# Attention and expert block on one core: when the products with the probabilities are issued, four quarters of the queries together or two and two

## The chip, the core and the metric

The kernel runs on one core of a Trainium2 chip. Time is device microseconds (us) of one execution. The kernel before takes 964.51 us, the median of three runs (964.04 to 965.43). Five engines work side by side: TensorE (PE, matrix products), VectorE (DVE), ScalarE (ACT), GpSimd (POOL) and SyncE (SP, which issues DMAs). Each runs its own list of instructions in order and waits for the others on semaphores.

## The reference

A block with adaptive layer norms: attention with 16 heads of 8 channels over 4 sequences of 1024 positions, and then a mixture of 8 experts of which each position takes two.

```python
h = _layernorm(x) * (1 + ca) + sa
q, k, v = (split into 16 heads of 8) h @ Wq.T + bq, h @ Wk.T + bk, h @ Wv.T + bv
scores = jnp.einsum('bhqd,bhkd->bhqk', q, k) / math.sqrt(D_K)
attn = jax.nn.softmax(scores, axis=-1)
out = jnp.einsum('bhqk,bhkd->bhqd', attn, v)
x = x + ga * (out @ Wo.T + bo)
h = _layernorm(x) * (1 + cb) + sb
x = x + gb * (top two of 8 experts of h, weighted)      # each expert 128 -> 512 -> 128
```

All of it is float32 in the reference. The change concerns only `einsum('bhqk,bhkd->bhqd')`, the product of the probabilities with the values.

## The kernel before

It has three stages. The first (to about 80 us) normalises, projects to queries, keys and values, and sends queries and keys out to DRAM, each split into three bf16 parts. The third (from about 746 us) runs the experts. The change lies in the second, attention, which takes the 64 pairs of a sequence and a head ("heads" from here on, n = 0 to 63) one after the other.

A head has 1024 keys and 1024 queries. The keys are taken in 8 steps of 128 (kt), so attention has 512 steps. In each step TensorE does this:

- Two **score products** (`scores`, L1641), one for each half of the queries: 128 keys by 512 queries, with 51 rows of contraction (8 channels in six combinations of bf16 parts, and three rows that subtract each query's maximum). ScalarE then takes the exponential of each (L959) and writes `probs`.
- Two **products for the maxima** (`scores_for_max`, L1630) of head n + 2: 128 queries by 512 keys, with 48 rows. VectorE reduces the two together to one maximum for each query (`reduce_max`, L1131). A head's operands lie in partitions 0 to 50 or 64 to 114, by its slot (`rows_of`), so a score product and the one for the maxima that follows it use different halves of the array's rows. One such pair is called a score pair here.
- Four **products with the probabilities** (`pv`, L1655), which belong to the step two steps back: the stationary operand is 128 keys by 32 columns of values in float32 (`v_stage`: 16 columns for each of two heads that share a bank), the moving one a quarter of the queries, 128 keys by 256 queries in float32. Quarter j goes to PSUM partitions 32j to 32j + 31 of bank 7, so each quarter uses another strip of 32 of the array's columns. A float32 product shows as two MATMUL records in the trace, so one call of `pv` has eight.

The order on TensorE is written out by hand in the loop over n, kt and half at L1752: score pair of half 0, score pair of half 1, then the four products of the step two back. Some places take more work: the tables `score_extra` and `max_extra` put transposes and small products of other parts ahead of a score product, among them `transpose_shift` (L1664, each head, at half 0 of kt = 3), `transpose_out` (L1674, every second head, at half 1 of kt = 4) and, for each of the first three sequences, the output's turn and projection, the columns, the router and the ranks.

The waits that matter here:

- `scores` waits until ScalarE has read the bank three scores back (`score_read`, a ring of three banks, `SBANKS`), and `scores_for_max` at half 0 until VectorE has read the pair of banks two maxima back (`max_read`).
- `pv(n, kt)` waits until the exponentials of step kt are written. It increments `pv_done`, which ScalarE waits for before it overwrites a slot of the ring `probs` (four steps deep, `RING`), and GpSimd before it restages values.
- For an even head, the first `pv` (kt = 0, issued in step kt = 2) waits for `pv_evac`: ScalarE copies bank 7 with the two heads before (`evac_pv`, L894) after their last `pv`, which is issued in step kt = 1, and ahead of the exponential of that step's half 1 (in `evac_pv`'s place j == 3).

Of the kernel before, what the change touches and what calls it, by code (L numbers as in the profile page):

```python
# [26 lines left out]
def adaln_block(nc, x_d, wq_d, bq_d, wk_d, bk_d, wv_d, bv_d, wo_d, bo_d,  # L27
# [6 lines left out]
    P = 128  # L34
    B, S, D = x_d.shape
    E, _, F = w1_d.shape
    H, DK = 16, D // 16
    MOD = 6
# [4 lines left out]
    QT = S // P  # L43
# [29 lines left out]
    HEADS = B * H  # L73
# [9 lines left out]
    with ctx:  # L83
# [3 lines left out]
        def sem(name):  # L87
            return ctx.enter_context(nc.semaphore(name))
# [132 lines left out]
        def bank(n, k=1):  # L221
            return psum[:, n * 512:(n + k) * 512]
# [56 lines left out]
        def scores_read(*name):  # L279
            return SBANKS + score_at[name] + 1  # L280
# [16 lines left out]
        def two_slots(r):  # L297
# [28 lines left out]
        pv_done, pv_evac, sums_inverted, v_staged, o_staged, last_staged, xg_ready = (  # L326
            sem(n) for n in ("pv_done", "pv_evac", "sums_inverted", "v_staged", "o_staged", "last_staged", "xg_ready"))
# [1234 lines left out]
        def _(pe):  # L1562
# [7 lines left out]
            for b in range(B):  # L1570
                last = mm(bank(3)[:, b * D:(b + 1) * D], silu_b[:, b, :], wmod[:, 2 * D:3 * D], start=True, stop=True)
# [4 lines left out]
            for n in range(4):  # L1576
                last = nc.tensor.transpose(bank(0)[:, n * D:(n + 1) * D], w_raw[:, n, :], ident[:, :])
# [44 lines left out]
            def scores_for_max(m, qt, half):  # L1622

                i, s = m // SLOTS, m % SLOTS
                if qt == 0 and half == 0:
                    pe.wait_ge(q_loaded[s], 3 * 16 * (i + 1))
                    pe.wait_ge(k_loaded[s // 2], 2 * 3 * 16 * (i + 1))
                if half == 0:
                    pe.wait_ge(max_read, max_at["max", m, qt] + 1)
                ins = mm(max_bank("max", m, qt, half=half), q_stack[rows_of(s, 0, ROWS), place(s), qt * P:(qt + 1) * P],  # L1630
                         k_stack[rows_of(s, 0, ROWS), place(s), half * 512:(half + 1) * 512], start=True, stop=True)
                if half:
                    ins.then_inc(max_ready, 1)

            def scores(n, kt, half):

                i, s = n // SLOTS, n % SLOTS
                if kt + half == 0:
                    pe.wait_ge(shift_loaded[s], 16 * (i + 1))
                pe.wait_ge(score_read, score_at["score", n, 2 * kt + half] + 1)  # L1640
                mm(score_bank("score", n, 2 * kt + half), k_stack[rows_of(s, 0, KROWS), place(s), kt * P:(kt + 1) * P],  # L1641
                   q_stack[rows_of(s, 0, KROWS), place(s), half * 512:(half + 1) * 512],
                   start=True, stop=True).then_inc(score_ready, 1)

            def pv(n, kt):

                i, s = n // SLOTS, n % SLOTS
                pe.wait_ge(score_read, scores_read("score", n, 2 * kt + 1))
                if kt == 0:
                    if s % 2 == 0:  # L1650
                        pe.wait_ge(pv_evac, 1 + n // 2)
                    if s % QUAD == 0:
                        pe.wait_ge(v_staged, 2 * i + s // QUAD + 1)
                for j in range(4):
                    last = mm(bank(PV)[32 * j:32 * j + 32, 0:PVW], v_stage[:, s, kt, :],  # L1655
                              probs[:, kt % RING, j * PVW:(j + 1) * PVW],
                              start=kt == 0 and s % 2 == 0, stop=kt == QT - 1 and s % 2 == 1)
                last.then_inc(pv_done, 1)

            def transpose_shift(m):  # L1660

# [5 lines left out]
            def transpose_out(m):  # L1667

                pe.wait_ge(pv_evac, 1 + m + 1)
                pe.wait_ge(score_read, score_at["out", m] + 1)  # L1670
                for t in range(2):

                    o_ps = score_bank("out", m)[:, 0:GT * 4 * HW].rearrange("p (j t e) -> p j t e", j=4, t=2)
                    last = mm(o_ps[:, :, t, :], pv_sb[:, m % 2, t * P:(t + 1) * P], ident[:, :],  # L1674
                              start=True, stop=True)
                last.then_inc(score_ready, 1)
# [13 lines left out]
            def project_out(g):  # L1690

                pe.wait_ge(wo_ready, 1)
                pe.wait_ge(score_read, scores_read("turn", g))
                pe.wait_ge(max_read, max_at["project", g] + 1)
                for t in range(GT):
                    ins = mm(max_bank("project", g)[:, t * D:(t + 1) * D], oT[:, g % KG, t * P:(t + 1) * P],  # L1696
                             wo_ga[:, g // KG, :], start=True, stop=True)
                ins.then_inc(max_ready, 1)
# [56 lines left out]
            for n in range(HEADS):  # L1755
                for kt in range(QT):
                    if (n, kt) in max_extra:
                        project_out(max_extra[n, kt][1])
                    for half in range(2):
                        if (n, 2 * kt + half) in score_extra:  # L1760
                            kind, which = score_extra[n, 2 * kt + half]
                            SCORE_EXTRA[kind](which)
                        scores(n, kt, half)
                        if n + AHEAD < HEADS:
                            scores_for_max(n + AHEAD, kt, half)
                    if kt >= 2:
                        pv(n, kt - 2)
                    elif n:
                        pv(n - 1, QT - 2 + kt)
            for kt in range(QT - 2, QT):  # L1770
                pv(HEADS - 1, kt)
            transpose_out(HEADS // 2 - 1)

            pe.wait_ge(dest_made, 1)
# [99 lines left out]
```

## Time and profile before

| | |
|---|---|
| median of three runs | 964.51 us |
| the profiled execution | 962.59 us |
| its span in the trace | 960.8 us |
| PE busy (matrix products) | 870.4 us, 91% |
| DVE busy | 812.0 us, 85% |
| ACT busy | 742.0 us, 77% |
| granted TensorE clock, mean over the span | 0.955 |

The span runs from the first to the last instruction; the other 1.8 us of the profiled execution lie around it. Busy shares are averages over the three stages. A matmul's record runs from its start to a modelled end, and records overlap: the spacing of starts, not the length of a record, tells what TensorE passes in a time. PEld is the load of stationary operands, which overlaps with products.

### The profile page before, as it was taken

To read this page: it belongs to the slowest core of one execution; us is meant where nothing else is said; L and a number is where in the kernel's file an instruction comes from. 1 tells how busy PE (TensorE), PEld (TensorE's weight loads), DVE (VectorE), ACT (ScalarE), POOL (GpSimd) and SP (SyncE) were. 2 spreads that over 40 slices of the span, in tenths; PEclk is the share of its full clock that TensorE was granted. 3 is DMA by queue.
4 is the path that set the end of the run, shared out by engine and by line. 5 is a ranking of instruction groups with operands and counts; after the bars stand their busy time and mean duration, and the time that the engine had idled before them with its cause. 6 is when DMAs were issued, how large, how long until landed. Compare 5 with 4: busy or idle time off the path is not lost.

```text
span 960.8 us, 20741 instructions
## 1 busy us (share of the span) xinstructions
PE 870.4 (91%) x7445; PEld 361.5 (38%) x7445; DVE 812.0 (85%) x1157; ACT 742.0 (77%) x1428; POOL 389.2 (41%) x750
## 2 busy tenths in 40 slices
PE   4679999999999999999999999999999678999970
PEld 3431332222232322223232222333222456888860
DVE  5799899999999899999989999998992585777773
ACT  2554899999989889998988999898899455777740
POOL 4441113554235223523522352361244147666672
PEclk9776999999999999999999999999999888999995
DMA  3352012101100201210020121002037436777754
GB/s 122 102 171 76 24 30 67 48 21 65 40 23 25 86 18 34 93 46 22 25 84 19 33 96 45 23 23 84 2 113 245 144 99 208 229 247 241 231 189 164
DMA packets 50356, 87.84 MB, mean 91 GB/s; under 512 B 11604, under 2 KB 22671, under 8 KB 50256
## 3 DMA queue, kind: packets, MB, share of 16 engines
q1 hardware_dynamic: 45264, 78.06, 25.9%
q0 software_dynamic: 4992, 8.48, 2.6%
q8 instruction: 59, 0.97, 0.4%
q14 instruction: 41, 0.34, 0.1%
HBM read 54.19 MB, written 33.74 MB: 92 GB/s over the span
## 4 chain that ended last, share of the span: by engine, by line
PE 55%; ACT 18%; DVE 15%; issue 6%; POOL 3%; DMA 2%; DVEq 0%; SPq 0%; POOLq 0%; ACTq 0%
PE psum L1655 18%; ACT probs L959 17%; PE psum L1641 17%; DVE nmax L1131 8%; PE psum L1798 5%; PE psum L1810 5%; PE psum L1674 2%; PE psum L1630 2%; POOL rows_dram L772 1%; POOL y_dram L824 1%; PE psum L1696 1%; PE psum L1787 1%; DVE stats L1054 1%; ACT pv_sb L894 1%; POOL rstd L604 1%
## 5 line engine op out<-in xcount | busy, mean ns | idle before, releaser
L1131 DVE TENSOR_REDUCE nmax<-psum 128x1 f32<-128x1024 f32 x512 | 596.9, 1214 | 42.0 <-PE psum L1630 41.0
L959 ACT ACTIVATE probs<-psum 128x512 f32<-128x512 f32 x1024 | 559.4, 594 | 62.4 <-PE psum L1641 55.4
L1630 PE MATMUL psum<-k_stack,q_stack 48*128 48x512 bf16 x1024 | 333.9, 390 | 8.5 <-DVE nmax L1131 4.1
L1641 PE MATMUL psum<-q_stack,k_stack 51*128 51x512 bf16 x1024 | 332.0, 384 | 9.9 <-ACT probs L959 3.9
L1655 PE MATMUL psum<-probs,v_stage 128*32 128x256 f32 x4096 | 327.8, 392 | 0.7
L635 POOL CAST nmax_p<-nmax 128x8 bf16<-128x8 f32 x64 | 12.2, 191 | 391.1 <-DVE nmax L1131 391.1
L1641 PEld LDWEIGHTS psum<-q_stack,k_stack 51*128 51x128 bf16 x1024 | 72.2, 93 | 229.7 <-ACT probs L959 174.2
L1655 PEld LDWEIGHTS psum<-probs,v_stage 128*32 128x32 f32 x4096 | 81.3, 108 | 193.6 <-ACT probs L959 150.5
L824 POOL DMA_INDIRECT y_dram<-y_rows,unit_to x92 | 99.0, 1076 | 45.1 <-issue 23.1
L1447 DVE TENSOR_TENSOR hid_hl<-hid,hid_hl 128x512 fp32r<-128x512 f32 x92 | 63.5, 693 | 33.4 <-ACT hid_hl L980 31.8
L1630 PEld LDWEIGHTS psum<-k_stack,q_stack 48*128 48x128 bf16 x1024 | 68.5, 93 | 31.0 <-DVE nmax L1131 21.9
L1798 PE MATMUL psum<-xuT,w1u 128*128 128x512 f32 x276 | 73.4, 418 | 7.0 <-issue 3.1
L772 POOL DMA_INDIRECT rows_dram<-row_buf,pos x64 | 63.7, 995 | 38.8 <-issue 21.1
L1810 PE MATMUL psum<-hid_hl,w2u 128*128 128x512 f32 x276 | 71.6, 409 | 0.0
L978 ACT ACTIVATE hid<-psum,w1u 128x512 f32<-128x512 f32 x92 | 60.9, 691 | 8.1 <-PE psum L1798 7.9
L1798 PEld LDWEIGHTS psum<-xuT,w1u 128*128 128x128 f32 x276 | 55.0, 201 | 22.0 <-issue 6.4
L1810 PEld LDWEIGHTS psum<-hid_hl,w2u 128*128 128x128 f32 x276 | 51.3, 193 | 10.8
L988 ACT ACTIVATE yT<-psum,w2u 128x512 f32<-128x512 f32 x23 | 15.9, 691 | 35.4 <-PE psum L1810 35.4
L980 ACT ACTIVATE hid_hl<-psum,w1u 128x512 fp32r<-128x512 f32 x46 | 31.7, 689 | 0.0
L889 ACT ACTIVATE nmaxT<-psum 24x128 bf16<-24x128 bf16 x64 | 16.4, 256 | 11.2 <-PE psum L1664 11.2
L1674 PE MATMUL psum<-ident,pv_sb 128*128 128x128 f32 x128 | 22.8, 300 | 0.5 <-ACT pv_sb L894 0.5
L1453 DVE TENSOR_TENSOR xuT<-psum,xuT 128x512 fp32r<-128x512 f32 x23 | 15.9, 691 | 7.6 <-ACT xuT L969 7.3
(210 smaller groups left out, 707.0 us busy)
## 6 DMA issues: line engine op xcount, KB each, us to landing
w1u<-w_dram SPq DMA_DIRECT2D x23, 514.0 KB, 4.4
w2u<-w_dram SPq DMA_DIRECT2D x23, 512.5 KB, 5.1
rows_dram<-no_rows SPq DMA_DIRECT2D x8, 780.0 KB, 5.8
xu<-rows_dram SPq DMA_DIRECT2D x23, 260.0 KB, 2.7
w_dram<-w_parts SPq DMA_DIRECT2D x8, 514.0 KB, 3.9
w_dram<-w_parts SPq DMA_DIRECT2D x8, 512.5 KB, 5.8
w_raw<-in_L_ffn_W SPq DMA_DIRECT2D x16, 256.0 KB, 3.2
q_dram<-q_parts SPq DMA_DIRECT2D x8, 384.0 KB, 2.9
```

The lines of the kernel that those rows point to most:

```text
L772: nc.gpsimd.indirect_dma_start(rows_dram, bass.IndirectOffsetOnAxis(ap=pos[:, pair % 2, n, at:at + 1], axis=0), row_buf[:, r, n, t, :], No ...
L824: nc.gpsimd.indirect_dma_start(y_dram, bass.IndirectOffsetOnAxis(ap=unit_to[:, u, t:t + 1], axis=0), y_rows[:, q, t, :], None, bounds_chec ...
L959: nc.scalar.activation(probs[:, kt % RING, half * 512:(half + 1) * 512], score_bank("score", n, j), ACT.Exp, scale=SCALE).then_inc(score_r ...
L978: ins = nc.scalar.activation(hid[:, fc, :], bank(fc), ACT.Gelu, bias=bias)
L1131: nc.vector.tensor_reduce(nmax[:, m % SLOTS, qt:qt + 1], both, AX.X, ALU.max, negate=True).then_inc(max_read, 1)
L1447: nc.vector.tensor_tensor(low, hid[:, fc, :], high.bitcast(F32), ALU.subtract).then_inc(low_done, 1)
L1630: ins = mm(max_bank("max", m, qt, half=half), q_stack[rows_of(s, 0, ROWS), place(s), qt * P:(qt + 1) * P], k_stack[rows_of(s, 0, ROWS), pl ...
L1641: mm(score_bank("score", n, 2 * kt + half), k_stack[rows_of(s, 0, KROWS), place(s), kt * P:(kt + 1) * P], q_stack[rows_of(s, 0, KROWS), pl ...
L1655: last = mm(bank(PV)[32 * j:32 * j + 32, 0:PVW], v_stage[:, s, kt, :], probs[:, kt % RING, j * PVW:(j + 1) * PVW], start=kt == 0 and s % 2 ...
L1674: last = mm(o_ps[:, :, t, :], pv_sb[:, m % 2, t * P:(t + 1) * P], ident[:, :], start=True, stop=True)
L1798: ins = mm(bank(fc), w1u[:, q, a * F + fc * P:a * F + (fc + 1) * P], xuT[:, q, b, :], start=j == 0, stop=j == 2)
L1810: ins = mm(bank(4), w2u[:, q, a * F + fc * P:a * F + (fc + 1) * P], hid_hl[:, q, b, fc, :], start=fc + j == 0, stop=fc == FC - 1 and j == 2)
```

## The change

The four products of a call of `pv` are split into two calls. `pv` takes a third argument, `half`, and issues quarters 0 and 1 or quarters 2 and 3; `pv_done` is incremented by the second call alone. The loop issues one call behind each score pair, where it issued four products behind two score pairs. The two steps that are left at the end of the last head are issued as four calls in a row. The number of products, their operands and their destinations are the same, and so are the lists of the other engines.

```diff
-            def pv(n, kt):
+            def pv(n, kt, half):
 
                 i, s = n // SLOTS, n % SLOTS
                 pe.wait_ge(score_read, scores_read("score", n, 2 * kt + 1))
...
-                for j in range(4):
+                for j in (2 * half, 2 * half + 1):
                     last = mm(bank(PV)[32 * j:32 * j + 32, 0:PVW], v_stage[:, s, kt, :],
                               probs[:, kt % RING, j * PVW:(j + 1) * PVW],
                               start=kt == 0 and s % 2 == 0, stop=kt == QT - 1 and s % 2 == 1)
-                last.then_inc(pv_done, 1)
+                if half:
+                    last.then_inc(pv_done, 1)
...
                         scores(n, kt, half)
                         if n + AHEAD < HEADS:
                             scores_for_max(n + AHEAD, kt, half)
-                    if kt >= 2:
-                        pv(n, kt - 2)
-                    elif n:
-                        pv(n - 1, QT - 2 + kt)
+                        if kt >= 2:
+                            pv(n, kt - 2, half)
+                        elif n:
+                            pv(n - 1, QT - 2 + kt, half)
             for kt in range(QT - 2, QT):
-                pv(HEADS - 1, kt)
+                for half in range(2):
+                    pv(HEADS - 1, kt, half)
```

TensorE's list, in step kt = 2 of the first head and the beginning of the next: before, L1641 and L1630 are a score pair, L1655 the products with the probabilities, L1664 the transpose of the next head's shift.

```order
L1641 MATMUL psum<-q_stack,k_stack 128x512 [waits score_read]
L1630 MATMUL psum<-k_stack,q_stack 128x512 [waits max_read]
L1641 MATMUL psum<-q_stack,k_stack 128x512 [waits score_read]
L1630 MATMUL psum<-k_stack,q_stack 128x512
L1655 MATMUL psum<-probs,v_stage 32x256 [waits v_staged,pv_evac,score_read]
L1655 MATMUL psum<-probs,v_stage 32x256 x3
L1664 MATMUL psum<-ident_b,nmax_p 24x128 [waits score_read,nmax_split]
```

The same place now (the transpose is L1665 here):

```order
L1641 MATMUL psum<-q_stack,k_stack 128x512 [waits score_read]
L1630 MATMUL psum<-k_stack,q_stack 128x512 [waits max_read]
L1655 MATMUL psum<-probs,v_stage 32x256 [waits v_staged,pv_evac,score_read]
L1655 MATMUL psum<-probs,v_stage 32x256
L1641 MATMUL psum<-q_stack,k_stack 128x512 [waits score_read]
L1630 MATMUL psum<-k_stack,q_stack 128x512
L1655 MATMUL psum<-probs,v_stage 32x256 [waits v_staged,pv_evac,score_read]
L1655 MATMUL psum<-probs,v_stage 32x256
L1665 MATMUL psum<-ident_b,nmax_p 24x128 [waits score_read,nmax_split]
```

Two of the four products, and the wait for `pv_evac` with them, moved ahead of the second score pair. The second place is TensorE's list around `transpose_out` in step kt = 4 of an even head, before:

```order
L1641 MATMUL psum<-q_stack,k_stack 128x512
L1630 MATMUL psum<-k_stack,q_stack 128x512
L1674 MATMUL psum<-ident,pv_sb 128x4x32 x2
L1641 MATMUL psum<-q_stack,k_stack 128x512
L1630 MATMUL psum<-k_stack,q_stack 128x512
L1655 MATMUL psum<-probs,v_stage 32x256 x4
```

And now (L1675 is the same transpose):

```order
L1641 MATMUL psum<-q_stack,k_stack 128x512
L1630 MATMUL psum<-k_stack,q_stack 128x512
L1655 MATMUL psum<-probs,v_stage 32x256 x2
L1675 MATMUL psum<-ident,pv_sb 128x4x32 x2
L1641 MATMUL psum<-q_stack,k_stack 128x512
L1630 MATMUL psum<-k_stack,q_stack 128x512
L1655 MATMUL psum<-probs,v_stage 32x256 x2
```

Here two products stand between the first score pair and the transpose, where the transpose followed the pair before.

## Rows read from the trace of the kernel before

**Rows 1.** The page: engines' busy time, and the granted clock in 40 slices.

```profile
PE 870.4 (91%) x7445; PEld 361.5 (38%) x7445; DVE 812.0 (85%) x1157; ACT 742.0 (77%) x1428; POOL 389.2 (41%) x750
...
PEclk9776999999999999999999999999999888999995
```

**Rows 2.** Busy time by stretch: attention, and the experts' stage.

```profile
core 0: us, PE busy (x) PEld busy (x) DVE busy (x) ACT busy (x) POOL busy (x), PEclk, DMA share, GB/s
84.00:746.00 662.00, 647.90 (x6474) 198.81 (x6470) 599.82 (x683) 588.09 (x1175) 235.78 (x588) 1.00 0.17 54
746.00:961.00 215.00, 167.03 (x799) 134.71 (x791) 145.59 (x342) 120.41 (x198) 119.67 (x116) 0.89 0.61 196
```

**Rows 3.** Timeline of PE over one step: start, length, line, count of records.

```profile
400.06 0.39 PE L1641 MATMUL psum<-q_stack,k_stack 51*128 51x512 bf16 x1
400.06 0.39 PE L1630 MATMUL psum<-k_stack,q_stack 48*128 48x512 bf16 x1
400.29 0.38 PE L1641 MATMUL psum<-q_stack,k_stack 51*128 51x512 bf16 x1
400.29 0.38 PE L1630 MATMUL psum<-k_stack,q_stack 48*128 48x512 bf16 x1
400.59 0.64 PE L1655 MATMUL psum<-probs,v_stage 128*32 128x256 f32 x8
401.17 0.39 PE L1641 MATMUL psum<-q_stack,k_stack 51*128 51x512 bf16 x1
```

**Rows 4.** The same with windows that cut the eight: one, first four, last four.

```profile
400.59 0.40 PE L1655 MATMUL psum<-probs,v_stage 128*32 128x256 f32 x1
400.59 0.42 PE L1655 MATMUL psum<-probs,v_stage 128*32 128x256 f32 x4
400.83 0.40 PE L1655 MATMUL psum<-probs,v_stage 128*32 128x256 f32 x4
```

**Rows 5.** Timeline of PE: float32 products with all 128 columns.

```profile
60.77 1.05 PE L1600 MATMUL psum<-wT,hT 128*128 128x128 f32 x8
```

**Rows 6.** Line L1600 in that stretch: shortest, median and longest record.

```profile
L1600 PE MATMUL psum<-wT,hT x8: 272/275/275, 60.8 to 61.5; 128*128 128x128 f32 x8
```

**Rows 7.** Groups of PE in attention (84 to 746 us).

```profile
L1655 PE MATMUL psum<-probs,v_stage 128*32 128x256 f32 x4096 | 327.8, 392 | 0.7
...
L1674 PE MATMUL psum<-ident,pv_sb 128*128 128x128 f32 x124 | 22.1, 300 | 0.0
...
L1696 PE MATMUL psum<-wo_ga,kf 128*128 128x128 f32 x48 | 6.9, 286 | 0.7 <-ACT probs L959 0.5 <-DVE nmax L1131 0.2
L1718 PE MATMUL psum<-gate_w,hT 128*128 128x8 f32 x48 | 5.9, 257 | 0.0
L1708 PE MATMUL psum<-ident,row_buf 128*128 128x128 f32 x24 | 3.9, 287 | 0.0
L1686 PE MATMUL psum<-ident,qf 128*128 128x128 f32 x24 | 3.9, 286 | 0.0
L1735 PE MATMUL psum<-wmod,silu_b 128*128 128x128 f32 x24 | 3.5, 288 | 0.0
```

**Rows 8.** Groups of ACT and DVE in attention: busy, mean ns, idle before.

```profile
L959 ACT ACTIVATE probs<-psum 128x512 f32<-128x512 f32 x1024 | 559.4, 594 | 62.4 <-PE psum L1641 55.4
...
L1131 DVE TENSOR_REDUCE nmax<-psum 128x1 f32<-128x1024 f32 x497 | 579.3, 1214 | 41.9 <-PE psum L1630 41.0
```

**Rows 9.** Timeline around the copy of bank 7.

```profile
206.29 0.40 PE L1655 MATMUL psum<-probs,v_stage 128*32 128x256 f32 x4
...
206.62 0.39 PE L1641 MATMUL psum<-q_stack,k_stack 51*128 51x512 bf16 x1
...
206.75 0.39 ACT L894 ACTIVATE pv_sb<-psum 128x256 f32<-128x256 f32 x1 [0.16 <-PE psum L1655]
206.84 0.38 PE L1641 MATMUL psum<-q_stack,k_stack 51*128 51x512 bf16 x1
...
207.24 0.64 PE L1655 MATMUL psum<-probs,v_stage 128*32 128x256 f32 x8
```

**Rows 10.** Timeline of PE around `transpose_out`.

```profile
395.99 0.39 PE L1641 MATMUL psum<-q_stack,k_stack 51*128 51x512 bf16 x1
...
396.31 0.71 PE L1674 MATMUL psum<-ident,pv_sb 128*128 128x128 f32 x4
```

## The prediction

> **What bounds the kernel now.** I read the page first, for the stages [rows 1]: PE is busy 91% of the span, DVE 85%, ACT 77%, and the granted clock is full through the middle. Then the busy time by stretch [rows 2]: attention, 84 to 746 us, has PE at 647.9 of 662.0 us, DVE at 599.8, ACT at 588.1, and a clock of 1.00. The change touches this stretch alone. Three engines near the full stretch don't tell which sets the pace, so the third view is the timeline of one undisturbed step [rows 3]. The reader is to look at the starts: score pair at 400.06, score pair at 400.29, products with the probabilities at 400.59, next score pair at 401.17. That is 0.23, 0.30 (0.31 with the digits that the rounding hides) and 0.57 us, 1.107 us together. PE passes from one to the next with no wait in it. ACT needs 2 x 0.594 us for its two exponentials, whose records overlap a little, and DVE 1.214 us for one reduction with the same overlap [rows 8]; both keep up with 1.107 us, without much to spare. So a step costs what PE's list costs, and each 0.01 us more on PE in each of 512 steps is 5 us at the end.
>
> **What a group of products costs, by its parts.** The eight records of one call start in two rounds: the first four at 400.59, the last four at 400.83 [rows 4]. Within a round the four starts lie 0.02 us apart in all, since four records of 0.40 us last 0.42 together: 0.007 us from strip to strip. So the four strips work at the same time, and a round takes 0.24 us. Is that 0.24 the time of one strip's stream, or of four streams that share a feed? The row that decides is a float32 product with all 128 columns: eight records in 1.05 us, each 0.275 long [rows 5, 6], so one each (1.05 - 0.275) / 7 = 0.111 us for 128 moving columns. For 256 moving columns that makes 0.22 us with no other strip at work. 0.22 + 3 x 0.007 = 0.24 is what the four take. The streams are thus not shared, and a round of two strips takes 0.22 + 0.007 = 0.227, all but the time of four.
>
> The change has the same 4096 records [rows 7], but in 1024 groups of two strips instead of 512 groups of four. One group falls from 0.572 (start to the next score pair) by two strips in each of two rounds, 4 x 0.007 = 0.027, to 0.545 us, and there are twice as many.
>
> **The step after.** Twice (score pair to products 0.309, products to the next score pair 0.545) is 2 x 0.854 = 1.708 us, against 0.226 + 0.309 + 0.572 = 1.107. That is +0.601 us for a step. What goes away is one spacing between score pairs (0.226) and four strips' offsets; what comes is a second group (0.545) and a second passage from score pair to products (0.309). 510 of the 512 steps have this form (two steps are left at the end, without score pairs, and cost the same within 1 us, since the strips are free to follow each other): 510 x 0.601 = **+306.5 us**.
>
> Part of that is the passage between the two shapes of product. Score pair to score pair takes 0.226 us, score pair to products 0.309 [rows 3]: 0.083 more; and from the last round to the next score pair 0.312 against 0.22 for a round: 0.09 more. The Trainium skill (TensorEngine Tiling (Array Packing), Key Properties) says that a change of the tiling mode drains TensorE; the trace agrees, with 0.08 and 0.09 us. By that rule alone, with nothing for strips left empty, the sum would be 2 more changes, 0.17 us a step, 88 us. By the rows, a second stream of 2 x 0.22 us comes on top of it. The same skill (TensorE: Matmul & The Clock Gate, Measured speedup vs the span model) puts 4 ns between strips where the rows show 7; with it a group would fall by 0.016 only, and the step would grow by 0.623, the sum by 318 us. I take the rows.
>
> **Corrections.** (a) Where extra work stood between the two score pairs, it already parted them: 31 `transpose_out`, 6 turns, 6 columns, 3 modulations and 3 routers, 49 places. There, score pair to transpose is 0.32 [rows 10] instead of 0.226, so the second group costs 0.09 less: -4.5 us.
> (b) PE's waits of before. 662.0 us hold 512 steps of 1.107, 566.8, and the extra products, 22.1 + 6.9 + 5.9 + 3.9 + 3.9 + 3.5 = 46.2 us [rows 7]. The other 49 us are waits for DVE and ACT after those extras, when both are behind (the transposes L1664 fill the passage behind a group and add little). With 1.708 us a step, DVE (1.214) and ACT (2 x 0.594) are ahead almost always, and catch up within a step or two. I take 42 of the 49 as gone, and keep 7 for the start, the boundaries of (c) and the bursts of router work on DVE: -42 us. The bounds are 0 and 49.
> (c) The wait for `pv_evac` is new. At 206.29 the last round of the two heads before starts; ACT's copy runs from 206.75 to 207.14, and the next products come at 207.24 [rows 9], 0.93 us behind the last round (its fourth start lies 0.02 us later than its first). Before, two score pairs filled that: products would have started at 0.312 + 0.226 + 0.309 = 0.85 without the wait. Now one pair does, 0.62 us, and PE stands 0.31 us. Behind the waiting instruction stands the whole list of PE, with the second score pair; ACT has its exponentials of the step before to do in that time, so only PE's own time counts: 31 x 0.31 = +9.6 us.
>
> The lists of ACT, DVE, POOL and SP are what they were. `pv_done` is incremented at the same place in a step; the ring's slack of two steps stays. DMAs in attention take 0.17 of the queues [rows 2] and have more time than before. The experts' stage is not touched.
>
> Sum: 306.5 - 4.5 - 42 + 9.6 = +269.6 us on the profiled execution's 962.6 (span 960.8 and 1.8 around it): 1232.2. The median of the runs lies 1.9 us above the profiled execution, so **1234 us** for a timed run.
>
> **Rivals.**
> *The streams share a feed.* If the 0.24 us of a round are four streams one behind the other in some common path, two take half: a group falls by 2 x 0.11 to 0.34, the step is 2 x (0.309 + 0.34) = 1.30, +0.19, 97 us in all; (a) and (c) stay, and since the slack is less, some 35 us of (b): 1030 to 1035 us. For it speaks that no group of two strips is in the trace. Against it speaks L1600 [rows 5], which needs all of 0.111 us for 128 columns on its own, so the round of four has no room for sharing.
> *Slower still: the waits stay.* If PE's 49 us are not waits for slower engines but latencies of chains (product, exponential, product), they stay, and so does (c): 962.6 + 306.5 - 4.5 + 10 = 1275. For it: ACT and DVE showed idle time waiting for PE too, 55.4 and 41.0 us [rows 8], so both sides waited for each other. Against it: with 0.5 us of slack in each step, nothing of a chain's length is left over.
> *The other side: a group of two hides.* Two strips leave half of the columns free; if the next score pair starts beside the second round, or the group fills the time in which PE waits for a bank, the second group costs little and the waits of (b) go. Place: behind each first score pair. It wins if the step stays under 1.107 + 42 / 510 = 1.19 us, that is if a group takes under 0.285 instead of 0.545. With nothing added it gives 962.6 - 42 = 921 us. Against it: a score pair needs all 128 columns, and the passages of 0.31 us show that it waits for the group's end each time [rows 3].
> *The clock falls* with half of the array empty. A step has six rounds of 0.21 to 0.22, 1.3 us of stream; at the lower of the two levels of the clock it doubles, +1.3 x 510 = 660 us, 1890 us. Before, the clock was 1.00 with streams of 4 x 0.22 in 1.107, 79%; now 6 x 0.22 in 1.708, 77%, so there is no idle time that would bring it down.
>
> **Chances.** Forecast 83%; shared feed 6%; waits stay 7%; hides 2%; clock 2%. The range takes 0 to 49 us for (b), 0 to 20 for (c) (twice the estimate), and 0.005 us either way in each of the four passages of a step, 10 us: 1205 to 1270 us holds the forecast's case and reaches to the waits that stay. What this measurement can tell from no change is about 0.2%, 2 us. Faster only if the group hides: 2%. Within 0.2%: 1%, since a sum of unrelated mechanisms would have to fall on it. Slower: 97%.
>
> **What the profile after would show.** Right: steps of 1.71 us, with starts 0.31 and 0.545 apart; groups of four records whose second two start 0.227 behind the first two; a count of 4096 records and some 600 us of PE time in them; ACT and DVE waiting for PE in nearly each step, DVE's wait for L1630 around 0.5 us times 496; the clock 1.00 in attention; attention some 930 us long, the experts' stage still 215; a wait of PE for ACT's L894 of about 0.3 us, 31 times. Wrong: a second round that starts 0.11 behind the first (shared feed); steps of unequal length with PE waiting for ACT or DVE (waits stay); a score pair that starts before the group is through (hides); a clock below 1.

## The result, and the profile after

The changed kernel takes 1252.16 us, the median of four runs (1251.66 to 1254.66), against 964.97 us for the kernel before. The ratio is 1.2985 with a 95% interval of 1.296 to 1.3011: 30% slower. The forecast was 1234 us, with a range of 1205 to 1270. Times here and below are medians of runs in the chip's faster state; one run of the kernel with the small group (1132 us, mean clock 0.867 against 0.94) was in a slower one and is left out. The page of the profile shows PE busy for 296 us more than in [rows 1], and the two engines beside it at a smaller share:

```profile
span 1250.5 us, 20773 instructions
PE 1166.6 (93%) x7445; PEld 444.4 (36%) x7445; DVE 846.5 (68%) x1157; ACT 803.3 (64%) x1428; POOL 388.9 (31%) x750
...
L1655 PE MATMUL psum<-probs,v_stage 128*32 128x256 f32 x4096 | 641.0, 392 | 6.4 <-ACT pv_sb L894 3.3
```

The count of records is the same 7445, and L1655 has its 4096 at the same mean of 392 ns as in [rows 7]; yet the time in which at least one of them runs went from 327.8 to 641.0 us. That is what a loss of overlap looks like in such a row: count and mean stay, busy time doubles. By stretch, as in [rows 2]:

```profile
84.00:1035.00 951.00, 944.33 (x6456) 281.63 (x6458) 634.93 (x683) 648.56 (x1175) 235.49 (x588) 1.00 0.12 37
1035.00:1250.00 215.00, 166.90 (x811) 135.06 (x805) 144.73 (x342) 121.11 (x199) 119.66 (x116) 0.90 0.61 196
```

Attention takes 951 us in place of 662, at a clock of 1.00 as before, and the experts' stage is as long as before: from the start of the last score product to the end of the span it is 216.5 us before and 216.0 now. From the first score product to the last it is 661.4 us before and 951.7 now. The whole loss lies in attention. There the timeline of PE (start, length, line, count), to be read beside [rows 3 and 4]:

```profile
500.23 0.39 PE L1641 MATMUL psum<-q_stack,k_stack 51*128 51x512 bf16 x1
500.23 0.39 PE L1630 MATMUL psum<-k_stack,q_stack 48*128 48x512 bf16 x1
500.55 0.62 PE L1655 MATMUL psum<-probs,v_stage 128*32 128x256 f32 x4
500.55 0.41 PE L1655 MATMUL psum<-probs,v_stage 128*32 128x256 f32 x2
500.79 0.39 PE L1655 MATMUL psum<-probs,v_stage 128*32 128x256 f32 x2
501.10 0.39 PE L1641 MATMUL psum<-q_stack,k_stack 51*128 51x512 bf16 x1
501.11 0.39 PE L1630 MATMUL psum<-k_stack,q_stack 48*128 48x512 bf16 x1
501.42 0.63 PE L1655 MATMUL psum<-probs,v_stage 128*32 128x256 f32 x4
501.98 0.39 PE L1641 MATMUL psum<-q_stack,k_stack 51*128 51x512 bf16 x1
```

(The fourth and fifth rows are the third one again, through windows that hold its first round and its second.) Two starts open the group at 500.55, and two more come at 500.79: a round of two strips takes 0.24 us, exactly what a round of four took. Score pair to group is 0.32, group to score pair 0.55 to 0.56, and a step, 500.23 to 501.98, 1.75 us. In full digits the records give 0.319, 0.559 and 1.756. DVE and ACT now wait for PE (us in total, times, longest wait):

```profile
DVE nmax L1131 <- PE psum L1630: 285.3, 485, 2.4
ACT probs L959 <- PE psum L1641: 241.8, 815, 4.7
```

DVE waited 41.0 us for L1630 before [rows 8], and waits 285.3 now, ahead of 485 of the 496 reductions of this stretch.

### The profile page after: what moved, and what is told of

The parts are those of the page before. It is cut to its first block, busy times and chain, and to the rows that moved or that the text cites. A ratio compares the mean times of both kernels' runs of the same rounds, so it can differ in the third digit from the quotient of the medians.

```text
span 1250.5 us, 20773 instructions
## 1 busy us (share of the span) xinstructions
PE 1166.6 (93%) x7445; PEld 444.4 (36%) x7445; DVE 846.5 (68%) x1157; ACT 803.3 (64%) x1428; POOL 388.9 (31%) x750
## 4 chain that ended last, share of the span: by engine, by line
PE 86%; DVE 5%; issue 3%; DMA 2%; POOL 2%; ACT 1%; SPq 0%; DVEq 0%; POOLq 0%
PE psum L1655 46%; PE psum L1641 26%; PE psum L1800 4%; PE psum L1812 4%; PE psum L1675 2%; DVE nmax L1131 1%; POOL rows_dram L772 1%; PE psum L1789 1%; DMA y_first<-y_dram 1%; POOL y_dram L824 1%; PE psum L1822 1%; PE psum L1630 1%; PE psum L1697 1%; DVE stats L1054 1%; DMA x_sb<-in_L_attn_x 0%
## 5 line engine op out<-in xcount | busy, mean ns | idle before, releaser
L1131 DVE TENSOR_REDUCE nmax<-psum 128x1 f32<-128x1024 f32 x512 | 626.1, 1224 | 286.1 <-PE psum L1630 285.3
L959 ACT ACTIVATE probs<-psum 128x512 f32<-128x512 f32 x1024 | 607.9, 597 | 245.9 <-PE psum L1641 241.8
L1655 PE MATMUL psum<-probs,v_stage 128*32 128x256 f32 x4096 | 641.0, 392 | 6.4 <-ACT pv_sb L894 3.3
L1630 PE MATMUL psum<-k_stack,q_stack 48*128 48x512 bf16 x1024 | 400.5, 395 | 5.8 <-ACT k_parts L866 3.2
L1641 PE MATMUL psum<-q_stack,k_stack 51*128 51x512 bf16 x1024 | 397.1, 388 | 0.0
L1641 PEld LDWEIGHTS psum<-q_stack,k_stack 51*128 51x128 bf16 x1024 | 94.6, 92 | 404.2 <-issue 339.7
L1655 PEld LDWEIGHTS psum<-probs,v_stage 128*32 128x32 f32 x4096 | 148.4, 108 | 239.8 <-ACT probs L959 210.0
L1630 PEld LDWEIGHTS psum<-k_stack,q_stack 48*128 48x128 bf16 x1024 | 93.6, 93 | 20.2 <-DVE nmax L1131 14.7
L894 ACT ACTIVATE pv_sb<-psum 128x256 f32<-128x256 f32 x32 | 12.3, 384 | 25.6 <-PE psum L1655 25.6
L1139 DVE RECIPROCAL rsum<-o_raw 128x128 f32<-128x128 f32 x4 | 3.8, 946 | 30.7 <-ACT o_raw L913 30.7
```

Of the source, the lines that this page charges most:

```text
L959: nc.scalar.activation(probs[:, kt % RING, half * 512:(half + 1) * 512], score_bank("score", n, j), ACT.Exp, scale=SCALE).then_inc(score_r ...
L1131: nc.vector.tensor_reduce(nmax[:, m % SLOTS, qt:qt + 1], both, AX.X, ALU.max, negate=True).then_inc(max_read, 1)
```

## The experiments

The theory: TensorE's own list sets the pace, and a group of products costs the same whether two or four strips of the array work in it, so splitting a group in two adds one more group. The rivals: a cost that goes with the number of products; a cost of the place between the two score pairs; and waits for VectorE or ScalarE. The ratios are against the kernel before on the same chip. The first three diffs and the last are against the changed kernel, the others against the kernel before.

### Twice the products in the same groups

```diff
-                for j in (2 * half, 2 * half + 1):
+                for j in range(4):
...
-                              start=kt == 0 and s % 2 == 0, stop=kt == QT - 1 and s % 2 == 1)
+                              start=kt == 0 and s % 2 == 0 and half == 0,
+                              stop=kt == QT - 1 and s % 2 == 1 and half == 1)
```

> The changed kernel with all four quarters in both groups, so that each product is done twice and numerator and sum of the softmax are both doubled: 8192 records of products in place of 4096. Theory (a group costs one passage and two rounds, however many of the four strips work): a group takes 0.572 in place of 0.558, 2 x 0.014 x 510 = 14 us, 1266 us (1255 to 1275). Rival (time goes with the number of products, through a shared feed or issue): a second two strips would cost what the first two do, 0.2 us or more a group, over 1450 us.

Measured: 1270.24 us (1269.75 to 1272.35), ratio 1.3159 (1.3123 to 1.3196). Twice the products cost 18 us on top of 1252. The page shows why:

```profile
L1655 PE MATMUL psum<-probs,v_stage 128*32 128x256 f32 x8192 | 655.8, 392 | 7.0 <-ACT pv_sb L894 3.5
```

8192 records, busy for 655.8 us against 641.0 us with 4096. The two strips that the change leaves empty are nearly free room in each group. So the change's price does not go with the number of products: the same 1024 groups cost 18 us more with twice as many in them, where the change from 512 groups to 1024 cost 287.

### Three strips and one

```diff
-                for j in (2 * half, 2 * half + 1):
+                for j in ((0, 1, 2), (3,))[half]:
```

> The changed kernel with quarters 0 to 2 behind the first score pair and quarter 3 alone behind the second. Theory (a first round takes 0.24 us whatever the number of strips from one to four, and the last start of the second round is followed by the next score pair after 0.31): group of three 0.565, group of one 0.55, the time within 5 us of 1252. Rival (a strip costs its own time somewhere): a round of one strip is well under 0.24 and the round of three over it.

Measured: 1253.90 us, a single run, within the 5 us of 1252. Timeline of PE:

```profile
400.23 0.40 PE L1655 MATMUL psum<-probs,v_stage 128*32 128x256 f32 x1
400.23 0.23 PE L1665 MATMUL psum<-ident_b,nmax_p 128*24 128x128 bf16 x1
400.47 0.38 PE L1655 MATMUL psum<-probs,v_stage 128*32 128x256 f32 x1
400.78 0.39 PE L1641 MATMUL psum<-q_stack,k_stack 51*128 51x512 bf16 x1
...
401.10 0.63 PE L1655 MATMUL psum<-probs,v_stage 128*32 128x256 f32 x6
401.66 0.39 PE L1641 MATMUL psum<-q_stack,k_stack 51*128 51x512 bf16 x1
```

One strip alone needs 0.24 us for its first round (400.23 to 400.47), and 0.31 more until the next score pair. The group of three takes 0.56 to the next score pair (401.10 to 401.66); in full digits its second round starts 0.240 us behind the first, too. So the first round takes 0.24 us with one, two, three or four strips. (The small record of L1665 between them is taken up below.)

### What a group costs without its stream

```diff
+                if half == 0:
+                    if kt or s % 2:
+                        none = HW * (1 - s % 2)
+                        mm(bank(PV)[0:HW, 0:16], v_stage[:, s, kt, none:none + HW], probs[:, kt % RING, 0:16],
+                           start=False, stop=False)
+                    return
-                for j in (2 * half, 2 * half + 1):
+                for j in range(4):
...
-                if half:
-                    last.then_inc(pv_done, 1)
+                last.then_inc(pv_done, 1)
```

> The kernel before, with one more call between the two score pairs of a step: one product on strip 0 with 16 moving columns and 16 stationary columns of zeros, so that nothing changes in the sums (left out where the bank's accumulation has not begun, one step in two heads). All four quarters stay behind the second pair. It asks what a group costs without its stream. Theory (of the 0.65 us a step of the change, two rounds of stream, 0.43, are the greater part, and the passages with the loads of the stationary operands the rest): the step grows by 0.319 - 0.226 = 0.09 for the passage in, and by 0.15 to 0.25 for two short rounds and the passage out, 0.24 to 0.34 in all, 125 to 175 us, less some 40 of waits that vanish: 1050 to 1105 us. Rival (the passages cost nearly all, and the stream is small beside them): 1200 us or more. Rival on the other side (a short product passes almost unseen): under 1000 us.

Measured: 1066.59 us (1066.11 to 1069.46), ratio 1.1038 (1.0986 to 1.1089), 100 us over the kernel before. Timeline of PE:

```profile
400.44 0.39 PE L1630 MATMUL psum<-k_stack,q_stack 48*128 48x512 bf16 x1
400.75 0.21 PE L1657 MATMUL psum<-probs,v_stage 128*16 128x16 f32 x2
400.90 0.39 PE L1641 MATMUL psum<-q_stack,k_stack 51*128 51x512 bf16 x1
```

The passage in is 0.32 (0.316 behind the second product of the pair, 0.319 behind the first), as for a real group, and the next score pair comes 0.15 us after the start of the small one. Against 0.226 from pair to pair that adds 0.319 + 0.148 - 0.226 = 0.24 us, and 0.01 for the second passage (below). The change adds 0.649 us a step. So about 0.25 of it, four tenths, is there for any group at all, and 0.40 is the two rounds of stream with half of the strips empty.

The 100 us themselves are not a clean price of the small groups. TensorE's clock stood at its lower level, 1.2 GHz, three times in this run's attention. The first of these stretches, and one at 2.4 GHz that ends just ahead of the second (columns as in [rows 2]):

```profile
84.00:114.00 30.00, 29.75 (x181) 8.62 (x178) 16.40 (x14) 16.24 (x29) 2.16 (x11) 0.50 0.14 41
120.00:380.00 260.00, 257.73 (x2604) 95.39 (x2604) 222.52 (x198) 209.00 (x412) 80.69 (x213) 1.00 0.13 39
```

TensorE passes 6 records in a microsecond in the first row (181 in 30 us) and 10 in the second. The other two stretches are 383 to 394 us (granted clock 0.53, 74 records) and 575 to 588 us (0.50, 85 records). The kernel before had the lower clock in attention only up to 90 us. By estimate from these counts, the run lost some 18 us by its clock, and the small groups cost some 80. The price of a group above is read from steps at the full clock and is free of this.

### All four behind the first pair

```diff
-                    if kt >= 2:
-                        pv(n, kt - 2)
-                    elif n:
-                        pv(n - 1, QT - 2 + kt)
+                        if half == 0:
+                            if kt >= 2:
+                                pv(n, kt - 2)
+                            elif n:
+                                pv(n - 1, QT - 2 + kt)
```

> The kernel before, with all four quarters behind the first score pair of a step and none behind the second. Theory (the number of groups costs, not their place): one group a step as before. PE's list: score pair to products 0.32, group 0.57, score pair to score pair 0.23, 1.12 us a step against 1.107, and the wait for ACT's copy of bank 7 comes (0.3 us, 31 times), which the waits for VectorE may swallow: 960 to 975 us. Rival (it is products between the two score pairs that cost, since the second exponential comes late): at least half of the 288 us, over 1100 us.

Measured: 1029.46 us, ratio 1.0661 (1.0632 to 1.0689). Both expectations were wrong: it is far under 1100, so the place between the pairs is not the change's price, but it does cost 64 us that I had not expected. The timeline of PE and DVE shows where:

```profile
487.19 2.48 DVE L1131 TENSOR_REDUCE nmax<-psum 128x1 f32<-128x1024 f32 x2
...
488.22 0.38 PE L1641 MATMUL psum<-q_stack,k_stack 51*128 51x512 bf16 x1
488.47 0.09 PEld L1630 LDWEIGHTS psum<-k_stack,q_stack 48*128 48x128 bf16 x1 [0.37 <-DVE nmax L1131]
488.47 0.39 PE L1630 MATMUL psum<-k_stack,q_stack 48*128 48x512 bf16 x1
488.79 0.64 PE L1655 MATMUL psum<-probs,v_stage 128*32 128x256 f32 x8
...
489.37 0.39 PE L1630 MATMUL psum<-k_stack,q_stack 48*128 48x512 bf16 x1
...
489.82 1.22 DVE L1131 TENSOR_REDUCE nmax<-psum 128x1 f32<-128x1024 f32 x1
```

The product for the maxima at 488.47 comes 0.25 us behind its score product; in an undisturbed pair they start together. It waits for its two PSUM banks, which the reduction two back has just released (487.19 + 1.22 = 488.41). Then the group stands between it and the second product for the same reduction (489.37), and the reduction ends only at 491.04. The pair of banks is held for 2.57 us, of which the group is 0.57 and its passages 0.1 more. With two such pairs of banks a step cannot be shorter than half of that, 1.28 us, where TensorE's list would take 1.107.

### The same with half of the reduction, to test the hold

```diff
-                both = psum[:, (MBANK + 2 * (max_at["max", m, qt] % 2)) * 512:][:, 0:1024]
+                both = psum[:, (MBANK + 2 * (max_at["max", m, qt] % 2)) * 512:][:, 256:768]
```

> The kernel with four quarters behind the first score pair (1029 us, 64 more than I had expected), with the reduction over the middle 512 scores alone: half of it is left out. Theory (a pair of maxima banks is held from its first product, through the group of products that now stands between its two, to the end of the reduction, 0.88 + 0.39 + 1.22 = 2.49 us, and there are two such pairs, so a step can't be under 1.25 us): with a reduction of 0.69 us the hold is 1.96 us, two steps of 1.117 have room for it, and the time falls to 945 to 962 us, next to the 947 of the kernel before with half of the reduction. Rival (products between the score pairs delay ScalarE, or the copy of bank 7 does it): above 1000 us.

Measured: 938.96 us, ratio 0.9725 (0.9682 to 0.9769). The 64 us are gone, and the time is 6 us under my lower bound. The rival falls. Halving the reduction shortens both the hold and VectorE's work; the first run under "Two attempts" below keeps the whole reduction and the group's place behind the first pair, takes the group out of the hold, and is at 963.45 us. So it is the hold. The same edit in the changed kernel:

> The changed kernel with the reduction over the middle 512 scores alone: half of it is left out. Theory (in the changed kernel PE's list alone sets the pace: the hold of a pair of maxima banks, 2.49 us, fits into two steps of 1.76): 1247 to 1254 us, no change. Rival (VectorE still makes PE wait in the changed kernel): 1230 us or less.

Measured: 1249.45 us, ratio 1.2939 (1.2882 to 1.2997), no change against 1.2985 within the two intervals. The changed kernel holds the banks as long as four_behind_first does, since a group stands between its two products as well, but its step of 1.756 us has room for it. And in the kernel before:

> The kernel before, where VectorE reduces the middle 512 of the 1024 scores to a maximum, so half of the reduction is left out (the subtracted number is then the maximum over half of the keys). It asks whose the 49 us of PE's waits in attention are. Theory (VectorE's, whose reductions start 1.13 us apart against PE's 1.107 a step): 915 to 935 us, and VectorE idle a third of the time. Rival (chains between PE and ScalarE): 955 to 965 us.

Measured: 947.21 us, ratio 0.9805 (0.9777 to 0.9834): 19 us, between both expectations. Not all of it is waits in attention: in the two traces the first score product comes 3.9 us earlier (79.1 against 83.0 us, since the maxima of the first two heads are made ahead of it), the stretch from the first score product to the last falls by 9.3 us (661.4 to 652.0, although TensorE's clock stood at its lower level from 496 to 503 us of the second), and 1.5 us lie behind it. So of PE's waits in the kernel before some 10 us were VectorE's. Whose the rest was, no run shows; ScalarE and the ring of score banks are what is left. One reading suggests it: in the stretch from 200 to 600 us ACT waits for L1641 in four_first_half_reduction for

```profile
ACT probs L959 <- PE psum L1641: 8.7, 25, 0.9
```

where the kernel before with half of the reduction shows

```profile
ACT probs L959 <- PE psum L1641: 30.4, 81, 1.1
```

and the first of the two is 8 us faster.

### Fewer groups than before

```diff
-                    if kt >= 2:
-                        pv(n, kt - 2)
-                    elif n:
-                        pv(n - 1, QT - 2 + kt)
+                    if kt % 2 and kt >= 3:
+                        pv(n, kt - 3)
+                        pv(n, kt - 2)
+                    elif kt == 1 and n:
+                        pv(n - 1, QT - 2)
+                        pv(n - 1, QT - 1)
```

> The kernel before with the change's direction turned round: eight products (two steps) behind four score pairs. Theory (each group saved takes its two passages and the lost overlap with it): two steps take 3 x 0.226 + 0.309 + 1.00 = 1.99 us on PE, 1.00 a step against 1.107. VectorE then sets the pace, with reductions that start 1.13 us apart and some 20 us of other work, 600 us and its own waits in place of 662: 920 to 945 us. Rival (VectorE and ScalarE already set the pace of before, or bursts make them wait): 958 to 970 us, no change. A second rival (a burst of eight starves ScalarE): over 975 us.

Measured: 1022.65 us, ratio 1.0564 (1.0516 to 1.0611): the second rival. The group of eight costs what was worked out (500.26 to 501.26 is 1.00 us for 16 records), but around it PE stands idle:

```profile
500.26 1.07 PE L1655 MATMUL psum<-probs,v_stage 128*32 128x256 f32 x16
501.26 0.39 PE L1641 MATMUL psum<-q_stack,k_stack 51*128 51x512 bf16 x1
...
501.49 0.38 PE L1641 MATMUL psum<-q_stack,k_stack 51*128 51x512 bf16 x1
501.75 1.08 ACT L959 ACTIVATE probs<-psum 128x512 f32<-128x512 f32 x2 [0.39 <-PE psum L1641]
501.80 0.23 PE L1664 MATMUL psum<-ident_b,nmax_p 128*24 128x128 bf16 x1
502.40 0.39 PE L1641 MATMUL psum<-q_stack,k_stack 51*128 51x512 bf16 x1 [0.37 <-ACT probs L959]
```

ACT has run dry during the group (0.39 us idle), then it gets several tiles within half a microsecond, and PE has to wait for it (0.37 us) since the ring has three banks. With half of the reduction:

> The kernel with eight products behind four score pairs (1023 us, where I had expected 920 to 945), with the reduction over the middle 512 scores alone: half of it is left out. Theory (the four score products of a burst come 0.23 us apart, the ring has three banks, and an exponential takes 0.6 us, so the fourth waits for ScalarE, which then stands idle beside the group of eight): that price stays, 985 to 1015 us. Rival (the maxima banks' hold is the greater part, as in four_behind_first): 900 to 950 us.

Measured: 1010.65 us, ratio 1.0457 (1.0426 to 1.0488). Half of the reduction takes away only 12 us here, and 19 in the kernel before. So VectorE is not the price: against the kernel before with the same half (947.21), the groups of eight cost 63 us. That these are the bursts is read from the rows above; no run removes the bursts alone.

### Two attempts at a faster one

The maxima half a step later against the scores: the cycle pair, pair, group stays, the banks' hold too, and the exponentials start evenly.

```diff
+            late = []
...
                         scores(n, kt, half)
+                        if late:
+                            scores_for_max(*late.pop())
                         if n + AHEAD < HEADS:
-                            scores_for_max(n + AHEAD, kt, half)
+                            if half:
+                                scores_for_max(n + AHEAD, kt, 0)
+                                late = [(n + AHEAD, kt, 1)]
```

with the four quarters behind half 0, as above. In the first of the two, `SHIFT_AT` is 7 instead of 6 as well.

> The kernel before with both products for the maxima moved half a step later against the scores, the four quarters behind the first score pair, and the shift's transpose at half 1. TensorE's cycle is pair, pair, group as before, and a pair of maxima banks is held only 0.23 + 0.39 + 1.22 us, but the two exponentials of a step now start evenly (one before and one after the group) and the copy of bank 7 has a whole step. Theory (the hold of the maxima banks was the price of four_behind_first, and even feeding of ScalarE was the 8 us that four_first_half_reduction gained over before_half_reduction): 940 to 962 us. Rival (VectorE's reductions at 1.13 us a step set the pace and swallow it): 962 to 968 us, no change. Rival (scores and maxima of one step now bind each other through late reads): over 975 us.

Measured: 963.45 us, ratio 0.9985 (0.9967 to 1.0003), no change.

> The same, with the shift's transpose left at half 0 of kt = 3, where it now parts two score pairs. Theory (a transpose between two pairs costs two passages more than one beside a group, 0.319 + 0.159 - 0.226 = 0.25 us against 0.04): 63 x 0.21 = 13 us more than the other on PE's list, 8 to 13 us where VectorE's pace hides some. Rival (it has the slack of VectorE's pace): within 3 us of the other.

Measured: 965.92 us, ratio 1.0004 (0.9983 to 1.0025), within 3 us of the other. In both, VectorE's pace is the likely reason: the reductions start 1.13 to 1.14 us apart in 297 of the 511 spacings of the kernel before and in 256 of the first of these, against 1.107 for TensorE's list. That was not tested by a run of its own, so it stays argued. No version that does the whole reduction beat the kernel before.

### Quarters exchanged

```diff
-                for j in (2 * half, 2 * half + 1):
+                for j in (2 - 2 * half, 3 - 2 * half):
```

> The changed kernel with quarters 2 and 3 behind the first score pair and 0 and 1 behind the second. Theory (a strip of the array takes the next product for it as soon as it is free itself, so the transpose of the shift, which uses strip 0, starts beside the group on strips 2 and 3): now strip 0 belongs to the group ahead of it, and the transpose comes only behind its second round, some 0.45 us behind the group's start in place of 0.01, which costs 63 x 0.05 = 3 us: 1255 us. Rival (TensorE starts the products in the order of the list and the 0.01 has another reason): the transpose stays at 0.01.

Measured: 1253.21 us, a single run, which can't tell 3 us from none. The timeline can. PE in the changed kernel, where the transpose L1665 stands in the list behind a group on strips 2 and 3:

```profile
208.65 0.41 PE L1655 MATMUL psum<-probs,v_stage 128*32 128x256 f32 x2
208.66 0.23 PE L1665 MATMUL psum<-ident_b,nmax_p 128*24 128x128 bf16 x1
208.89 0.39 PE L1655 MATMUL psum<-probs,v_stage 128*32 128x256 f32 x2
209.21 0.39 PE L1641 MATMUL psum<-q_stack,k_stack 51*128 51x512 bf16 x1
```

And with the quarters exchanged, where it stands behind strips 0 and 1:

```profile
222.40 0.62 PE L1655 MATMUL psum<-probs,v_stage 128*32 128x256 f32 x4
222.86 0.22 PE L1665 MATMUL psum<-ident_b,nmax_p 128*24 128x128 bf16 x1
223.01 0.39 PE L1641 MATMUL psum<-q_stack,k_stack 51*128 51x512 bf16 x1
```

In the first, the transpose (output in partitions 0 to 23, so strip 0) starts 0.01 us behind the group and before the group's second round, though it stands behind the whole group in the list; the group to the next score pair is 0.56 as if it weren't there. In the second it starts 0.46 behind, after the second round, and the next pair comes 0.61 behind the group. In these rows each strip takes its next product when that strip is free.

## Why the prediction came out as it did

**The mechanism** was right: the streams of the strips run side by side, two strips take about as long as four, and each step has one more group. What bears it is the groups' busy time (327.8 to 641.0 us) and the run with twice the products (+18 us).

**The step was mis-sized**: 1.708 us by the working, 1.756 measured. That is 0.048 x 510 = 24 us. Two terms made it. First, the round. I read 0.24 as 0.22 for a stream and 0.007 for each further strip, so that a round of two would take 0.227. The runs show 0.24 for one, two and three strips too: the 0.02 us are no offsets of strips but belong to the first round of any group. Only the spread of the last starts shrinks, 0.013, and a group went from 0.572 to 0.559, not to 0.545. The last rows of the kernel before could have told it. There 24 records follow each other without a passage, and the second round starts 0.240 us behind the first, but the third only 0.216 behind the second (shown at the end of this document). Second, the passage in. I took 0.309 from [rows 3], where the second score pair of a row of two goes over to the group. A pair that comes behind a group itself takes 0.319, which [rows 10] show for the transpose (395.99 to 396.31), and which I used for that term alone. In the changed kernel each pair is of that kind. The Trainium skill (TensorE: Matmul & The Clock Gate, Measured speedup vs the span model), with 4 ns between strips, gave 318 us for the sum of the steps; the rows give 0.649 x 510 = 331, against my 306.5. That is nearer, yet the spacing of strips in the rows stays 7 ns: what was off was the reading of the round.

**Waits that vanish**, -42: the account is 289.7 us of span = 331 (steps) - 4.6 (places already parted) - 2.3 (63 transposes that now pass beside a group) + 8.4 (the copy of bank 7) - x, so x = 43. It is a remainder and not a measurement, and so near to 42 partly by luck, since the 42 was a choice within 0 to 49. split_half_reduction shows that next to none of VectorE's is left: its score products take 950.7 us from first to last, against 951.7. That some of these waits were VectorE's is borne out by before_half_reduction (some 10 us in attention); that the others were ScalarE's, as the prediction has it, no run shows. Its sentence that VectorE keeps up with 1.107 us was wrong by 0.02: in most steps its reductions start 1.13 to 1.14 us apart.

**The copy of bank 7**, +9.6: timeline of PE and ACT in the changed kernel.

```profile
265.24 0.39 PE L1641 MATMUL psum<-q_stack,k_stack 51*128 51x512 bf16 x1
...
265.35 0.38 ACT L894 ACTIVATE pv_sb<-psum 128x256 f32<-128x256 f32 x1 [0.79 <-PE psum L1655]
...
265.83 0.62 PE L1655 MATMUL psum<-probs,v_stage 128*32 128x256 f32 x4 [0.21 <-issue]
```

The group starts 0.59 behind its score pair in place of 0.32, 0.1 us after the copy ends: 0.27 us here, and 0.27 on average over the 31 places (0.28 to 0.33 in 28 of them, none in three), 8.4 us in all. The size was right. The page puts only 3.3 us of it down to the copy (L1655 in the first rows of this document's result), and this row calls its idle time "issue": how long the group is late is told by the starts. In the kernel before the group was late in these places, too, by 0.12 us on average, 3.6 us, which is among the 49 of (b).

**Places already parted**, -4.5: score pair, group, transpose now take 0.319 + 0.556 where 0.319 stood, so the group adds 0.556 there and 0.649 elsewhere; right.

**The experts' stage and the clock**: unchanged, as forecast.

**The rivals.** Shared feed: it needed a second round 0.11 behind the first, and the rows show 0.24. The group that hides: each score pair starts 0.31 behind the last round. Waits that stay: x would have to be near 0, and split_half_reduction excludes VectorE's. The clock: 1.00 in attention.

So the forecast was 18 us low of 287: 24 for the step, less some 4 in the other places, less 2 that it added for a median above the profiled execution (1252.16 and 1252.33: there is no such distance here).

## What to carry to other kernels

When small products share the array by strips, count groups, not products: here a group cost 0.56 us with two strips and 0.57 with four, and a quarter of a microsecond even with almost no stream. Before moving a group between two producers of one reduction, add up how long their PSUM buffers are then held; that alone cost 64 us in one of the experiments. And take a passage's price from a row where the instruction ahead comes in the same way as it will after the change.

## What the runs showed of the hardware that was not expected

- The first round of a group of float32 products on strips takes 0.24 us with one to four strips; rounds that follow it within a group take 0.216 us. The last steps of the kernel before show both, in windows that begin at the first, the second and the third round:

```profile
744.63 0.42 PE L1655 MATMUL psum<-probs,v_stage 128*32 128x256 f32 x4
744.87 0.61 PE L1655 MATMUL psum<-probs,v_stage 128*32 128x256 f32 x8
745.09 0.61 PE L1655 MATMUL psum<-probs,v_stage 128*32 128x256 f32 x8
```

- In the last steps of the changed kernel calls of two strips stand one behind the other with no score pair between, and quarters 0 and 1 run beside 2 and 3 again. Its last 20 records, five calls, take 1.49 us, from 1034.85 us on, where five groups with score pairs between take 0.56 each.

- The transpose L1665, which needs only strip 0, starts ahead of records that stand before it in the list, 0.23 us ahead of the second round of the group on strips 2 and 3.
- A score pair that follows a group takes 0.319 us to the next group, one that follows a score pair without a wait 0.309.
